# Attention bias as a full-height matmul, and an unpaired score loop, in an eight-core transformer layer

**Profiler page.** The page is one execution under the profiler, slowest core; times in us unless marked ns, Lnnn a source line. Parts: engine busy times, 40 slices in busy tenths (PEclk is TensorE's granted clock), DMA queues, the critical chain, the costliest instruction groups (busy, mean ns, idle before and its releaser), DMA issues.

```text
span 9262.0 us, 67439 instructions; the slowest of 8 cores (9167.1 to 9262.0 us)
## 1 busy us (share of the span) xinstructions
PE 5999.1 (65%) x20106; PEld 1978.7 (21%) x20106; DVE 2854.6 (31%) x3641; ACT 2103.0 (23%) x2102; POOL 357.4 (4%) x659
## 2 busy tenths in 40 slices
PE   4667787777774777878887544555546665635536
PEld 1211111111112111111111222222222222222212
DVE  0034444444435444333332512222211112131131
ACT  0023333333332333333332201111100000010111
POOL 0000000000000000000000000000011111000000
PEclk8765555555557555565655767888878887768768
DMA  6551111111122111000001122222222223323333
GB/s 87 73 90 53 51 51 51 53 53 50 50 77 95 47 53 53 28 5 4 4 3 41 64 73 87 96 96 95 95 93 84 83 86 101 104 102 107 121 127 102
DMA packets 393227, 645.12 MB, mean 70 GB/s; under 512 B 210469, under 2 KB 304678, under 8 KB 370855
## 3 DMA queue, kind: packets, MB, share of 16 engines
q1 hardware_dynamic: 276984, 356.08, 12.4%
q0 software_dynamic: 67824, 227.06, 9.1%
q10 hardware_dynamic: 48064, 57.68, 2.0%
HBM read 483.97 MB, written 197.13 MB: 74 GB/s over the span
## 4 chain that ended last, share of the span: by engine, by line
PE 48%; DVE 19%; ACT 11%; DMA 11%; issue 6%; SPq 2%; DVEq 1%; POOL 1%; another core or an unknown queue 0%; ACTq 0%; POOLq 0%
PE pA L154 11%; PE pB L154 8%; ACT arena L154 7%; PE pH L154 7%; PE pG L154 6%; DVE arena L154 4%; DVE stat L154 4%; PE pC L154 4%; PE pV L154 4%; PE pE L154 3%; DVE y L154 3%; PE pD L154 2%; DMA w2f<-w 2%; PE pT L154 2%; DMA w2full<-w2qT_d 2%
## 5 line engine op out<-in xcount | busy, mean ns | idle before, releaser
L154 DVE TENSOR_TENSOR arena<-arena 128x1024 bf16<-128x1024 bf16 x992 | 686.6, 692 | 1767.0 <-ACT arena L154 1656.0
L154 PE MATMUL pV<-arena,v_tm 128*128 128x512 bf16 x2048 | 915.2, 599 | 19.6 <-ACT arena L154 19.6
L154 PE MATMUL pA<-arena,k_fm 128*128 128x512 bf16 x1024 | 575.4, 562 | 476.9 <-ACT arena L154 419.5
L154 ACT ACTIVATE arena<-pA,beta_s 128x1024 bf16<-128x1024 f32 x512 | 570.7, 1115 | 1231.0 <-PE pA L154 1175.2
L154 PE MATMUL pT<-consts,xqrow 128*128 128x128 bf16 x1408 | 125.2, 241 | 1074.9 <-DVE w1t L154 572.6
L154 ACT ACTIVATE arena<-pB,beta_s 128x1024 bf16<-128x1024 f32 x512 | 570.6, 1114 | 702.0 <-PE pV L154 492.2
L154 PE MATMUL pG<-w1t,xq_fm 128*128 128x512 bf16 x2816 | 638.7, 386 | 78.6 <-DVE htile L154 53.3
L154 PE MATMUL pH<-w1t,xq_fm 128*128 128x512 bf16 x2816 | 661.3, 396 | 0.1
L154 PE MATMUL pB<-arena,k_fm 128*128 128x512 bf16 x1024 | 585.1, 571 | 0.0
L154 PE MATMUL pB<-attn,onesrb 1*128 1x512 bf16 x960 | 546.2, 569 | 0.0
L154 PE MATMUL pA<-attn,onesrb 1*128 1x512 bf16 x960 | 540.7, 563 | 0.0
(11 more groups left out here) (116 smaller groups left out, 4677.9 us busy)
## 6 DMA issues: line engine op xcount, KB each, us to landing
w1f<-w SPq DMA_DIRECT2D x88, 1024.0 KB, 5.4
w2full<-w2qT_d SPq DMA_DIRECT2D x64, 1408.0 KB, 13.6
w1q_d<-w1qb POOLq DMA_DIRECT2D x176, 256.0 KB, 2.6
h_d<-htile POOLq DMA_DIRECT2D x176, 256.0 KB, 2.3
w2f<-w ACTq DMA_DIRECT2D x16, 2816.0 KB, 12.1
hrow<-h_d SPq DMA_DIRECT2D x16, 2816.0 KB, 9.7
xqrow<-w1q_d SPq DMA_DIRECT2D x72, 512.0 KB, 3.4
w2q_d<-w2qb POOLq DMA_DIRECT2D x16, 1408.0 KB, 12.8
```

The lines of the kernel that those rows point to most:

```text
L154: ins = getattr(e, meth)(*args, **kw)
```

**Old kernel.**

| what | value |
|---|---|
| time, median of 2 runs | 9,349.31 us (9,305.71 to 9,392.92) |
| profiled execution, its own time | 9,263.53 us |
| its span, slowest core | 9,262.0 us (cores 9,167.1 to 9,262.0) |
| busy: TensorE, VectorE, ScalarE | 65%, 31%, 23% of the span |
| mean granted TensorE clock, core 1 | 0.679 of 2.4 GHz |
| granted clock, 2,500 to 2,700 us (attention) | 0.53 |
| granted clock, 6,000 to 6,400 us (feed-forward) | 0.83 |
| one exponential, 128 x 1024 | 1.11 us |
| reciprocal of the denominators, 1 x 1024, once a head | 6.55 us |
| row of the bound on VectorE, 1 x 1024, once a head | 1.21 + 0.68 + 0.68 + 0.74 + 0.68 = 4.0 us |
| copy of a 128 x 1024 PSUM tile by VectorE | 1.22 us |

**Computes.**

```python
q = rope((x @ wq.T + bq).reshape(B, T, H, D))      # B 4, T 4096, H 16, D 128
k = rope((x @ wk.T + bk).reshape(B, T, KV, D))     # KV 4: four heads share one k, v
v = (x @ wv.T + bv).reshape(B, T, KV, D)
scores = einsum('btkgd,bskd->bkgts', qg, k) * D ** -0.5
scores = scores + tril(ones((T, T)))               # adds 1 or 0, hides nothing
p = softmax(scores, axis=-1)
out = einsum('bkgts,bskd->btkgd', p, v).reshape(B, T, C) @ wo.T + bo
...
x = layernorm(x + out)                             # then the feed-forward block
```

**Patch.** The bound's row is broadcast to 128 partitions once a head (two matmuls of one row into pC, and a copy into one of two SBUF buffers), and is added to the scores by a matmul with 128 contraction rows, all 1/128. The pairing is undone: scores of chunk j, exponential of chunk j, v product of chunk j-1. The scores of chunk j wait for the exponential of chunk j-2. Rows that lay in the two buffers move into `attn`.

```diff
+                ones_f=np.full((128, 128), 1.0 / 128, dtype=np.float32)
+                .astype(BF),
...
+        ONESF = consts[:, H * D + 129:H * D + 257]
...
+        sgbb_bufs = [x2t[:, 0:TG], xqt[:, 0:TG]]
...
-            nsig = P.op("vector", "tensor_copy", sgb, sgrow, inc=(ve, 1))
+            sgb = attn[0:1, h * TG:(h + 1) * TG]
+            nrow = P.op("vector", "tensor_copy", sgb, sgrow, inc=(ve, 1))
+            nbc = 0
+            for th in range(TH):
+                nbc = P.op("tensor", "matmul",
+                           pC[:, th * 512:th * 512 + 512], onesrb[:],
+                           sgb[0:1, th * 512:th * 512 + 512],
+                           start=True, stop=True,
+                           waits=[(ve, nrow), (ve, nsgc)] if th == 0 else (),
+                           inc=(pe, 1))
+            sgbb = sgbb_bufs[h % 2]
+            ev_w = [(pe, nbc), (sp_x2, spill_x2[0]), (sp_xq, spill_xq)]
+            nsig = P.op("vector", "tensor_copy", sgbb, pC[:, 0:TG],
+                        waits=ev_w, inc=(ve, 1))
+            ve_sgc[0] = nsig
             yield (nqpre, nqh, nsig)
...
-                for a in range(0, NS, 2):
-                    for j in (a, a + 1):
...
-                                else:
-                                    wts = [(ac, exp_slot2[1 - slot2])]
...
-                            n_sc = P.op("tensor", "matmul",
-                                        psc[:, th * 512:th * 512 + 512],
-                                        onesrb[:],
-                                        sgb_cur[0:1, th * 512:th * 512 + 512],
-                                        start=False, stop=True, inc=(pe, 1))
...
-                    if a >= 2:
-                        pv_pair(a - 2)
...
+                for j in range(NS):
+                    slot2 = j % 2
+                    slot3 = j % 3
+                    psc = PSC2[slot2]
+                    n_sc = 0
+                    for th in range(TH):
+                        wts = []
+                        if th == 0:
+                            wts = [(ac, exp_slot2[slot2])]
...
+                        P.op("tensor", "matmul",
+                             psc[:, th * 512:th * 512 + 512],
+                             k_fm[:, kv * S + j * 128:kv * S + j * 128 + 128],
+                             qh[:, th * 512:th * 512 + 512],
+                             start=True, stop=False,
+                             waits=wts, inc=None)
+                        n_sc = P.op("tensor", "matmul",
+                                    psc[:, th * 512:th * 512 + 512],
+                                    ONESF,
+                                    sgbb_cur[:, th * 512:th * 512 + 512],
+                                    start=False, stop=True, inc=(pe, 1))
...
+                    if j >= 1:
+                        jp = j - 1
                         for th in range(TH):
...
+                            npv[jp] = P.op(
                                 "tensor", "matmul",
                                 pV[:, th * 512:th * 512 + 512],
...
+                                start=(jp == 0), stop=False,
+                                waits=wts, inc=(pe, 1))
...
+                recrob = attn[0:1, h * TG:h * TG + TG]
                 ve_recip = P.op("vector", "tensor_copy", recrob, recro,
```

More of the change, by code:

```diff
@@ L239, in _build @@
     onesrb_d = dt("ones_rowb", [1, 128], BF16, kind="ExternalInput").ap()
+    onesf_d = dt("ones_f", [128, 128], BF16, kind="ExternalInput").ap()
     scalec_d = dt("scale_col", [128, 1], F32, kind="ExternalInput").ap()
@@ L272, in _build @@
     with es:
-        consts = sb(es, "consts", [128, H * D + 129], BF16)
+        consts = sb(es, "consts", [128, H * D + 257], BF16)
         mbase = sb(es, "mbase_s", [128, MW], BF16)
@@ L347, in _build @@
         P.op("sync", "dma_start", out=onesrb[:], in_=onesrb_d, inc=(ldi, 16))
+        P.op("sync", "dma_start", out=ONESF, in_=onesf_d, inc=(ldi, 16))
         P.op("sync", "dma_start", out=scalec[:], in_=scalec_d, inc=(ldi, 16))
@@ L368, in _build @@
         sgrow = xres[0:1, 0:TG]
-        sgrowb = None
         x2t = sb(esc, "x2t", [128, 1024], BF16)
-        sgrowb = x2t[0:1, 0:TG]
-        recrob = None
         xqt = sb(esc, "xqt", [128, 1024], BF16)
-        recrob = xqt[0:1, 0:TG]
+        sgbb_bufs = [x2t[:, 0:TG], xqt[:, 0:TG]]
         i32q = sb(esc, "i32q", [128, 512], I32)
@@ L662, in emit_wq_load, with emit_q_chain @@
                                  inc=(lwq[h % 2], 16))
-        def emit_q_chain(g, h, sgb, q_extra=(), boundary=False):
+        def emit_q_chain(g, h, q_extra=(), boundary=False):
             wqb = arena[:, A_WQB + (h % 2) * NC * 128:
@@ L711, in emit_q_chain @@
             if boundary:
-                sg_w += [(lxr[0], lxr[0].n), (sp_x2, spill_x2[0])]
-            ve_sgc[0] = P.op("vector", "tensor_copy", sgrow, pC[0:1, 0:TG],
-                             waits=sg_w + dg, inc=(ve, 1))
+                sg_w += [(lxr[0], lxr[0].n)]
+            nsgc = P.op("vector", "tensor_copy", sgrow, pC[0:1, 0:TG],
+                        waits=sg_w + dg, inc=(ve, 1))
+            ve_sgc[0] = nsgc
             P.op("vector", "tensor_scalar", sgrow.bitcast(I32),
@@ L738, in _build @@
                   [(ve, ve_y1[0]), (ve, ve_y1[1])])
-            bchain = emit_q_chain(g, 0, x2t[0:1, 0:TG], q_extra=bx,
-                                  boundary=(g > 0))
+            bchain = emit_q_chain(g, 0, q_extra=bx, boundary=(g > 0))
             next(bchain)
@@ L743, in _build @@
             nqpre, nqh, nsigdone = next(bchain)
-            sgb_cur = x2t[0:1, 0:TG]
+            sgbb_cur = sgbb_bufs[0]
             if cfg.debug and g == 0:
@@ L763, in _build @@
                 ptr = [None] * NS
[L764 to L772, removed]
-                        for th in range(TH):
-                            npv[jj] = P.op(
+                for j in range(NS):
[7 more added lines that the diff above has]
+                            wts = [(ac, exp_slot2[slot2])]
+                            if j == 0:
+                                wts += [(ve, nsigdone), (ve, ve_recip)]
+                                if h == 0 and g > 0:
+                                    wts += [(ve, ve_y1[0])]
+                            if j == 1:
+                                wts += [(ve, ve_recb)]
+                                if h == 0 and g > 0:
+                                    wts += [(ve, ve_y1[1])]
+                        P.op("tensor", "matmul",
[9 more added lines that the diff above has]
+                                    start=False, stop=True, inc=(pe, 1))
+                    ptreg = arena[:, A_PT + slot3 * TG:A_PT + (slot3 + 1) * TG]
+                    ptr[j] = ptreg
+                    pg = ([(pe, npv[j - 3]), (ve, treed[j - 3])]
+                          if j >= 3 else pt_guard0[slot3])
+                    dg = [(sod, pt_sod[slot3])] if (cfg.debug and
+                                                    pt_sod[slot3]) else []
+                    mixed = (g * NMIX <= j < (g + 1) * NMIX)
+                    if mixed:
+                        pts = arena[:, A_PTS:A_PTS + TG]
+                        nex = P.op("scalar", "activation", pts, psc[:, 0:TG],
+                                   AF.Exp, bias=beta[:, g * NS + j:g * NS + j + 1],
+                                   scale=1.0,
+                                   waits=[(pe, n_sc), (ve, mix_nrd[0])],
+                                   inc=(ac, 1))
+                        off = (NMIX - 1 - (j - g * NMIX)) * 128
+                        nrd = P.op("vector", "tensor_tensor", ptreg, pts,
+                                   mbase[:, off:off + TG], ALU.mult,
+                                   waits=[(ac, nex)] + pg + dg,
+                                   inc=(ve, 1))
+                        mix_nrd[0] = nrd
+                        ready = (ve, nrd)
+                    else:
+                        nex = P.op("scalar", "activation", ptreg, psc[:, 0:TG],
+                                   AF.Exp, bias=beta[:, g * NS + j:g * NS + j + 1],
+                                   scale=1.0,
+                                   waits=[(pe, n_sc)] + pg + dg, inc=(ac, 1))
+                        ready = (ac, nex)
+                    exp_slot2[slot2] = ac.n
+                    rd[j] = ready
+                    if cfg.debug and g == 0 and h == 0 and j < 4:
+                        nd = P.op("gpsimd", "dma_start",
+                                  out=dbg["pt"][:, j * TG:(j + 1) * TG],
+                                  in_=ptreg, waits=[ready], inc=(sod, 16))
+                        pt_sod[slot3] = nd
+                    if j >= 1:
+                        jp = j - 1
+                        for th in range(TH):
+                            wts = []
+                            if th == 0:
+                                wts = [rd[jp]]
+                                if jp == 0:
```

(58 more changed lines are left out.)

**Outcome.** Run time went down by 7.0%.

The new kernel takes 0.9303 of the time before (95% interval 0.9237 to 0.9368), 7% less. The median of its 12 runs is 8,816.29 us (8,591.74 to 8,957.27), beside 9,327.66 us (9,213.15 to 9,488.17) of 10 runs of the kernel before; the medians hold runs in which one die had a lower clock, which the ratio leaves out. The profiled execution took 8,608.01 us, with a span of 8,606.5 us: 655 us less than the 9,262.0 us before.

A forecast was written before the change was run, and what follows sets the result against it. TensorE, at a clock fallen to 0.50, was taken to bound attention. Saving 1,220 us less about 250, 115 and 190 us nets about 660 us off 9,262 us; likeliest 8,700 us, range 8,400 to 9,080 us.

The forecast's parts named there:

- the 660 us of the forecast: Whole kernel: the net saving expected, 1,220 us in attention less about 250, 115 and 190 us.
- one-row matmuls let the clock fall: Attention loop: bias matmuls using one of 128 contraction rows, a third of the matmuls, let TensorE's clock fall to 0.50.
- The floor of 3.58 us a pair at the high clock: Attention loop: TensorE's work alone for a pair of key chunks, without the exponential wait; 6.17 us at the low clock.
- 4.4 us a pair, limited by ScalarE and VectorE: Attention loop: expected pace after the change, with 1.11 us exponentials and weight quantization sharing both engines; saves 2.4 us a pair.
- the 1,220 us and 555 us of the forecast: Attention: gross saving of 2.4 us on 16 pairs of 32 heads, and the deductions of about 250, 115 and 190 us.
- undoing the pairs removes most of their wait: Attention loop: scores waiting for the exponential two chunks back removes most of the 0.61 us wait a pair.
- The new wait of 190 us for the broadcast: Each head: TensorE stands behind VectorE's row chain before it can broadcast the row, 32 times 6 us.
- The cold start of each head, 115 us: Start of each head: a cold restart of TensorE behind the 6.5 us reciprocal, 115 us off the saving.
- the 250 us for pairs that were already fast: Attention behind the projection: pairs already running fast there gain less, about 250 us off the saving.
- The other side, 9,360 us with the clock still at 0.50: Attention: lost pairing gives back only part of 310 us, new waits cost 320 us; no chance of its own, slower 0.03.

**Why the prediction was right.**

The main cause of the 7%: the bias matmul of one contraction row became one of 128 rows. With the old paired order and only this bias matmul new, the kernel took 0.9524 of the time before (0.9358 to 0.969); with the new order and the bias matmul left at one row it took 1.0002 (0.996 to 1.0044). The time forecast, 8,700 us with 8,400 to 9,080 us as the range, held: the ratio is 0.9303 (0.9237 to 0.9368), and the profiled execution took 8,608 us. Of the steps behind it some were right, and errors in others cancelled: that the profiled saving of 655 us is so near the 660 us of the forecast is partly luck, and 47 us of it are an earlier start of attention on the profiled core, which no trace puts down to the change.

**That one-row matmuls let the clock fall: borne out.** Over attention the mean granted clock rose from 0.58 to 0.79. The nearest pair of stretches has the old order and the same wait of 1.03 us ahead of each pair of chunks: with one row the clock fell to 0.50 after two pairs, with 128 rows TensorE was busy 8.25 of 12 us and kept 1.00. With the new order and one row, TensorE was busy 20.53 of 21 us and stayed at 0.50. So the busy share of the profile by itself does not tell which level is granted. Idle time counts as well: in the new kernel the clock was 0.57 for 4 us behind a wait of 3.72 us and then came back to 1.00 in the same loop, and without any bias matmul it was 0.71 over attention, with TensorE busy about 52% of it instead of 59%. The Trainium skill, page "TensorE: Matmul & The Clock Gate", section "What's actually happening", says that the clock is set by how busy TensorE has recently been; the falls behind waits agree with that, but if busy means occupied by instructions, the stretch at 0.50 with 20.53 of 21 us contradicts it. That 64 rows left the clock at 0.56, and that grouping the one-row matmuls did so too, shows that neither half the height nor half the changes of height is enough. Whether it is the rows themselves or the changes of height that hold the clock down is not fully parted, since every kernel with a low clock had both. Whether a 128-row matmul of mostly zeros would do was not tried.

**The floor of 3.58 us a pair at the high clock: wrong, a term that was left out.** The prediction took the work of the old pair at the high clock for that of the new one ("the same count and width"). But between matmuls of unequal height the weight load showed: 0.53 us from start to start at the low clock and 0.32 at the high one, where equal heights have 0.43 and 0.215. That is 0.106 us each, four times a chunk, 1,024 chunks: 434 us of TensorE. Twelve matmuls of 0.215 us are 2.58 us, and the pair measures 2.99 us. A separate test of that price: with the one-row matmuls grouped, four changes of height less in a pair, it took 5.56 us instead of 6.00. Of the 1,134 us of busy time that TensorE lost in attention about 700 are then the clock's, by this estimate, which prices every change of height alike.

The Trainium skill, same page, section "LDWEIGHTS (loading the stationary operand)", says that a load's time goes by its columns and not by its rows; the trace agrees, 97 ns for the one row of ones and 101 ns for the 128 rows of k in the kernel before. The Trainium skill's section "The mechanism", same page, lists loads as overlapping with running matmuls only when the row groups differ, beside a sentence that also lets a load go ahead into a background weight buffer. Here loads between matmuls of the same 128 rows are hidden (starts 0.215 us apart), which the list alone does not give, and those at a change between 128 and 64 rows or one are not.

**4.4 us a pair, limited by ScalarE and VectorE: wrong as a single pace.** Pairs without quantization and without the mask run at 2.99 us. Where chunks are multiplied by the mask, v products wait 0.81 us for VectorE and a chunk takes 2.26 us, 4.5 us a pair. Where weights are quantized, that work on ScalarE and VectorE breaks in with waits of up to 4.0 us on TensorE. From 3,920 to 4,220 us, without quantization, 77 exponentials fitted before and 107 fit now; from 700 to 2,300 us, with it, 381 before and 424 now. All in, that is 1.1 us saved a chunk in the one and 0.4 us in the other. TensorE's busy time fell by 1,134 us and 523 us returned as waits. These stand near the 1,220 us and 555 us of the forecast by coincidence: its 1,220 us already allowed for waits, and only 190 of its 555 us were waits. Taking all bias matmuls away gave only 125 us more, at a clock that fell from 0.79 to 0.71.

**That undoing the pairs removes most of their wait: true in the trace, but without value alone.** At the low clock a pair went from 6.78 to 6.00 us and the time did not move, as the broadcast's wait took 186 us, waits ahead of the v products rose from 19 to 184 us in attention, and the clock fell a little further. With the bias matmul of 128 rows the same order was worth 249 us (spans of 8,855.0 and 8,606.5 us), about 90 of them because TensorE waited less for the broadcast.

**The new wait of 190 us for the broadcast: right.** It measured 186.5 us, and with the broadcast four chunks later, and nothing else changed, the span fell by 165 us to 8,441.9 us. It is the part of the change that costs time.

**The cold start of each head, 115 us, and the 250 us for pairs that were already fast** were not tested by themselves; the traces give estimates. The restart is there: in a head of the new kernel, after 8.54 us of waiting, the first ten matmuls of the loop took 4.24 us (3,380.20 to 3,384.44 us), and at the high clock they would take 2.15 us. At 2.1 us a head that is about 67 us. In the kernel before, three pairs behind the projection ran at the high clock in the head that was read; at 2.17 us each (6.78 less 4.61 us) that is about 210 us over 32 heads.

**The other side, 9,360 us with the clock still at 0.50,** needed waits of 10 us a head. With 64 rows in the bias matmul and the new order the clock did stay low, at 0.56 over attention, with 5.8 us of wait a head, and the time was 0.9929 of before (0.9845 to 1.0013): no gain, but not slower.

**What to carry to other kernels.**

Look at the granted clock beside the busy share. Here TensorE, busy without a gap at 0.50, had matmuls of one contraction row among full ones in its stream, and closing the gaps brought nothing (ratio 1.0002). Padding that matmul to the full 128 rows cost no matmul time in the loop and gave 4.8% by itself (3.1 to 6.4%), through the clock and through weight loads that no longer show. Once the rows were full, waits still cost clock: 0.57 behind a wait of 3.72 us. When the padding needs an operand from another engine, ask for it some steps ahead of its use: that was worth another 165 us.

**What the runs showed of the hardware that was not expected.**

- A weight load shows, 0.106 us, where consecutive matmuls differ in height: 0.32 instead of 0.215 us from start to start at the high clock, 0.53 instead of 0.43 us at the low one. 64 rows among 128 pay it like one row.
- TensorE stayed at a granted clock of 0.50 over 21 us in which it was busy 20.53 us, with a third of its matmuls at one row, and over 21.1 us without a gap with a third at 64 rows. With full-height matmuls it kept 1.00 in a loop in which it was busy 8.25 of 12 us.
- Full height does not keep the clock up by itself: behind a wait of 3.72 us it was 0.57 for 4 us and then 1.00 again in the same loop, and over attention it was 0.79 with the bias matmuls and 0.71 without them, where TensorE was idle for a larger share.
